# Local attention: the mask of allowed keys in 64x64 tiles, and the rotated parts of q summed on VectorE

## The chip, the cores and the metric

The kernel runs on one NeuronCore of a Trainium2 chip, as one launch. The metric is the device time of that launch in microseconds: the median of several executions. The engines of a core run independently and meet through semaphores: TensorE (PE, matrix products into PSUM), VectorE (DVE), ScalarE (ACT), GpSimd (POOL) and SyncE (SP, which issues the DMAs).

## The reference

Input x has 32 sequences of 128 tokens with 128 features. Four blocks are each added to x: a gated cross-attention, a two-layer local-attention transformer, a masked cross-attention, and a mixture of eight experts. The change touches the second block alone. What one of its two layers computes, cut to what matters:

```python
HEADS, DIM_HEAD, WINDOW, QK_SCALE = 8, 64, 64, 8.0
h = shift_token(x)
q, k, v = split(h @ wqkv)                       # 8 heads of 64
q = l2norm(q) * qs
k = l2norm(k) * ksc
q = q * cos * scale + rotate_half(q) * sin * scale      # rotary, with xpos scale
k = k * cos / scale + rotate_half(k) * sin / scale
sim = einsum(q * QK_SCALE, k)
mask = (i < j) | (i > j + WINDOW) | (j == -1)   # i: query position, j: key position
attn = softmax(where(mask, -finfo.max, sim))
x = x + (attn @ v) @ wo
h = layernorm(shift_token(x)) * lg + lb         # and a gated MLP:
a, g = split(h @ w1 + b1)
x = x + (a * gelu(g)) @ w2 + b2
```

A sequence has 128 tokens, so a query at i may see the keys i-64 to i: a band in a 128x128 square of queries and keys.

## The kernel before

The program has seven stages: a narrow attention stage, then for each of two layers a wide stage (the local attention, `wide_stage`) and a GLU stage (the MLP), then a second narrow stage, then the experts. Each stage has a `slot(i)` for each engine; `slots_in_order` interleaves the stages so that a stage's first slots overlap the last of the one before. The order of the work on every engine is this written order; semaphores do the rest. Nothing else schedules.

In the wide stage slot i works on several sequences at once, each further along the pipeline. All tensors are float32 unless said otherwise. For one sequence q, in order:

- TensorE transposes z (L1189), ScalarE copies it shifted by a token into hT (L1111, L1112), TensorE projects q and k into qk_bank (L1197, two products of 512 columns, each of which the trace shows as two passes) and v into v_bank (L1207).
- ScalarE copies qk_bank to raw (L1117) and its squares to square (L1121). GpSimd multiplies raw, with the halves of each head swapped, by the sine table into half_turn (L1074). VectorE multiplies qk_bank by the cosine table into rot (L982) and sums the squares into norms (L972); GpSimd raises these to the power -1/2 (L1091).
- The rotated vector is rot + half_turn. VectorE adds the two for k only, 512 of the 1024 columns (L990), and multiplies k by its inverse norm (L997). For q the sum is left to TensorE: transpose_qk transposes each of the four 128x128 blocks of q's rot into turn_bank and then adds the transpose of the same block of half_turn to it by accumulation (L1220, L1221). The four blocks of k need one transpose each (L1224). ScalarE copies turn_bank to qkT (L1135). The inverse norm of q is applied later, as the scale of the exponential.
- `scores` first writes the mask into score_bank, which is two PSUM banks of 512 columns, four heads each: identity (bfloat16) times band, repeated four times (L1233, one matmul of 128x512 per bank), band being 0 for allowed and -2^100 for other pairs. Then eight heads' products of 64 rows each accumulate on it (L1240; even heads use partitions 0 to 63, odd heads 64 to 127).
- VectorE takes the row maxima (L1003) and the bias (L1007), ScalarE the exponentials with their row sums (L1145, eight), GpSimd and VectorE divide (L1080, L1021), TensorE transposes the probabilities into turn_bank (L1253), VectorE copies them to probT (L1031), TensorE multiplies by the values (L1263), ScalarE copies the result (L1153), and TensorE projects it (L1273); VectorE adds that to z (L1037).

What sets the order around the change: in TensorE's slot the order is transpose_z(i), scores(i-3), transpose_prob(i-4), project_v(i-2), project_attended(i-5), times_values(i-4), transpose_qk(i-2), project_qk(i). In ScalarE's slot it is raw, attended, square, shifted tokens, v, the eight exponentials of i-3, and last the copy of qkT of i-2, for which the next slot's scores wait. In VectorE's slot the sum for k (L990) stands between the division of the second half and the row maximum.

The masks of the second narrow stage are written in the same way as the mask is after the change (L721, L772): identity blocks of 64x64 from the two halves of the partitions into the two halves of PSUM, with a second copy of the mask whose halves of rows are swapped.

## Time and profile before

| | |
|---|---|
| median of 3 runs | 1519.18 us (1515.38 to 1519.78) |
| the profiled execution | 1514.84 us, of which span 1513.1 us |
| TensorE busy, share of the span | 94% |
| VectorE busy | 70% |
| ScalarE busy | 62% |
| GpSimd busy | 45% |
| wide stage, layer 0 | about 320 to 610 us of the span |
| wide stage, layer 1 | about 693 to 992 us of the span |

All times of the trace are microseconds from the span's start. Matmuls are pipelined: the next may start long before the end shown for one, so that the distance from start to start is what one costs in a stream. In the trace's names buffer numbers are left out (w_rot_l is rot0 or rot1 of either layer), and consts_bf is the table that holds the bfloat16 identity and band. A float32 product of the trace counts twice where it passes twice; a transpose passes once. Engine PEld is TensorE loading weights. The granted clock is a share of TensorE's full 2.4 GHz.

### The profile page before, as it was taken

How to read it: one execution, taken by the hardware profiler on the slowest of the kernel's cores; microseconds unless marked ns; L12 is line 12 of the kernel's file. 1: busy time of each engine (PE TensorE's matmuls, PEld its weight loads, DVE VectorE, ACT ScalarE, POOL GpSimd, SP SyncE). 2: the span in 40 equal slices, each digit the busy share in tenths (PEclk: the TensorE clock that was granted, in tenths of full speed). 3: DMA queues.
4: the chain of work that ended last, by engine and by line, in shares of the span. 5: the costliest groups of instructions: out<-in, count | busy, mean ns of one | idle time of the engine just before them, and what ended most of it. 6: DMA issues, size and time to landing. Idle time of an engine off the chain costs nothing. (4 is left out here: it accounts for less than half of the span.)

```text
span 1513.1 us, 42222 instructions
## 1 busy us (share of the span) xinstructions
PE 1416.5 (94%) x16630; PEld 1018.5 (67%) x16630; DVE 1058.1 (70%) x2489; ACT 941.8 (62%) x2498; POOL 687.7 (45%) x840
## 2 busy tenths in 40 slices
PE   3999999969999999797999999979899999999999
PEld 2777777746777776564677777656577777766776
DVE  3677777768888887574888888857456566565665
ACT  1455555459898897334889898833365666655433
POOL 3345544459888887114788888712201111000000
PEclk9999999999999999899999999989799999999999
DMA  8100000000000000000000000020200000000000
GB/s 240 49 3 3 3 3 3 3 1 1 5 5 6 6 6 5 4 1 1 1 5 5 6 6 6 5 59 1 57 2 3 2 2 3 3 2 9 15 15 21
DMA packets 36260, 21.88 MB, mean 14 GB/s; under 512 B 13101, under 2 KB 35042, under 8 KB 35810
## 3 DMA queue, kind: packets, MB, share of 16 engines
q1 hardware_dynamic: 36066, 19.19, 4.9%
q8 instruction: 134, 2.20, 0.6%
q14 instruction: 60, 0.49, 0.1%
HBM read 12.91 MB, written 2.10 MB: 10 GB/s over the span
## 5 line engine op out<-in xcount | busy, mean ns | idle before, releaser
L1145 ACT ACTIVATE w_prob_l<-w_score_bank_l,w_bias_l,w_inv_norm_l 128x128 f32<-128x128 f32 x512 | 226.0, 470 | 5.6 <-DVE w_bias_l L1007 5.6
L301 DVE TENSOR_REDUCE n_negmax<-n_s_bank 128x8 f32<-128x1024 f32 x128 | 156.4, 1222 | 103.2 <-PE n_s_bank L727 101.7
L1074 POOL TENSOR_TENSOR w_half_turn_l<-w_raw_l,w_rot_s_l 128x256 f32<-128x256 f32 x256 | 204.8, 830 | 38.0 <-ACT w_raw_l L1117 38.0
L1091 POOL TENSOR_TENSOR w_inv_norm_l<-w_clipped_l,minus_half 128x16 f32<-128x16 f32 x64 | 204.7, 3199 | 5.7 <-ACT w_prob_l L1145 0.6
L571 ACT ACTIVATE n_prob<-n_q_bank 128x512 f32<-128x512 f32 x256 | 135.4, 600 | 87.5 <-PE n_q_bank L782 87.5
L727 PE MATMUL n_s_bank<-n_qk,n_qm 32*128 32x128 f32 x2048 | 152.2, 288 | 0.9 <-DVE n_negmax L301 0.9
L727 PEld LDWEIGHTS n_s_bank<-n_qk,n_qm 32*128 32x128 f32 x2048 | 129.0, 192 | 26.7 <-issue 15.6
L1003 DVE TENSOR_REDUCE w_negmax_l<-w_score_bank_l 128x8 f32<-128x1024 f32 x64 | 78.4, 1225 | 81.4 <-PE w_score_bank_l L1240 81.4
L1197 PE MATMUL w_qk_bank_l<-w_qkv,w_hT_l 128*128 128x512 f32 x256 | 122.9, 603 | 9.2 <-DVE w_rot_l L982 7.1
L1145 ACT ACTIVATION_READ_ACCUMULATOR w_prob_l<-w_score_bank_l,w_bias_l,w_inv_norm_l 128x1 f32 x512 | 112.2, 219 | 0.0
L1668 DVE SCALAR_TENSOR_TENSOR x_all<-x_y,x_weight,x_all 128x128 f32<-128x128 f32 x256 | 72.0, 344 | 50.8 <-PE x_y L1777 50.5
L1080 POOL TENSOR_TENSOR w_prob_l<-w_prob_l,w_inv_sum_l 128x512 f32<-128x512 f32 x64 | 66.5, 1040 | 68.6 <-DVE w_inv_sum_l L1014 68.5
L418 POOL TENSOR_SCALAR n_var_eps<-n_mv 128x8 f32<-128x8 f32 (+1 forms) x16 | 3.2, 200 | 206.6 <-DVE n_mv L287 185.2
L1777 PEld LDWEIGHTS x_y<-e_w,x_hg 128*128 128x128 f32 x576 | 76.6, 193 | 27.3 <-issue 25.7
L1715 ACT ACTIVATE x_hg<-x_hid,e_b 128x512 f32<-128x512 f32 x72 | 48.9, 687 | 71.9 <-PE x_hid L1750 71.9
L1273 PEld LDWEIGHTS w_out_bank_l<-w_o,w_attT_l 128*128 128x128 f32 x512 | 69.5, 199 | 31.5 <-issue 27.8
L982 DVE TENSOR_TENSOR w_rot_l<-w_qk_bank_l,w_rot_c_l 128x512 f32<-128x512 f32 x128 | 81.7, 677 | 6.1 <-ACT w_square_l L1121 6.1
L1240 PEld LDWEIGHTS w_score_bank_l<-w_qkT_l 64*128 64x128 f32 x1024 | 62.8, 189 | 27.1 <-issue 27.1
L1117 ACT ACTIVATE w_raw_l<-w_qk_bank_l 128x1024 f32<-128x1024 f32 x64 | 65.6, 1025 | 24.2 <-PE w_qk_bank_l L1197 24.2
L1777 PE MATMUL x_y<-e_w,x_hg 128*128 128x128 f32 x576 | 80.3, 276 | 0.0
L1263 PE MATMUL w_v_bank_l<-w_probT_l,w_value_l 128*64 128x128 f32 x1024 | 70.9, 281 | 9.9 <-DVE w_probT_l L1031 3.1
L1455 ACT ACTIVATE m_gel_l<-m_gate_l,m_b 128x512 f32<-128x512 f32 (+1 forms) x48 | 32.9, 685 | 75.3 <-PE m_gate_l L1502 74.2
(211 smaller groups left out, 3572.9 us busy)
## 6 DMA issues: line engine op xcount, KB each, us to landing
x_all<-in_x SPq DMA_DIRECT2D x4, 512.0 KB, 7.2
ctx_all<-in_ctx SPq DMA_DIRECT2D x4, 512.0 KB, 7.3
mask<-in_mask SPq DMA_DIRECT2D x4, 512.0 KB, 6.8
out<-x_all SPq DMA_DIRECT2D x8, 256.0 KB, 2.3
before<-z_all SPq DMA_DIRECT2D x16, 127.0 KB
w_qkv<-in_L_ffn_wqkv SPq DMA_DIRECT2D x2, 768.0 KB
e_w<-in_L_ffn_w SPq DMA_DIRECT2D x2, 512.0 KB
mask<-neg_mask SPq DMA_DIRECT2D x2, 512.0 KB, 5.3
```

The source lines that it names most:

```text
L301: dve.tensor_reduce(negmax[q % 2][:, 8 * half:8 * half + 8], s_bank[:, :].rearrange("p (h k) -> p h k", h=8), AX.X, ALU.max, negate=True). ...
L571: act.activation(prob[u][:, k, :, :].rearrange("p v t -> p (v t)"), q_bank[k][:, :], ACT.Exp).then_inc(s["exp_done"], 1)
L727: last = pe.matmul(s_bank[:, at:at + P], qm[u][rows32, v, :], qk[u][rows32, 1, :], start=first, stop=True, skip_group_check=True)
L982: last = dve.tensor_tensor(by_head(rot[u]), by_head(qk_bank), rot_c[:, a, :].unsqueeze(1).broadcast_to([P, WH, WD]), ALU.mult)
L1003: dve.tensor_reduce(negmax[u][:, :], score_bank[:, :].rearrange("p (h k) -> p h k", h=WH), AX.X, ALU.max, negate=True).then_inc(s["max_rea ...
L1074: last = pool.tensor_tensor(half(half_turn, t), half(raw, 1 - t), table, ALU.mult)
L1091: pool.tensor_tensor(inv_norm[u][:, :], clipped[u][:, :], g["minus_half"][:, 0:2 * WH], ALU.pow).then_inc(s["inv_norm_ready"], 1)
L1145: last = act.activation(prob[u][:, slot, :], score_bank[:, slot * P:(slot + 1) * P], ACT.Exp, scale=inv_norm[u][:, head:head + 1], bias=bi ...
L1197: last = pe.matmul(qk_bank[:, IN * a:IN * (a + 1)], hT[q % 3][:, :], wqkv[:, IN * a:IN * (a + 1)], start=True, stop=True)
L1263: last = pe.matmul(v_bank[row:row + WD, col:col + P], value[q % 3][:, h, :], probT[q % 2][:, 4 * (h % 2) + h // 2, :], start=True, stop=True)
L1668: last = dve.scalar_tensor_tensor(out=x, in0=y[k % 3][:, j, :], scalar=weight[:, GROUP * t + j, e:e + 1], in1=x, op0=ALU.mult, op1=ALU.add)
L1777: last = pe.matmul(y[k % 3][:, j, :], hg[k % 3][:, j * P:(j + 1) * P], w2[:, e, :], start=(e < E), stop=True)
```

## The change

Two edits in the wide stage, for both layers.

The first is in how the mask is written. The table of constants gets a second copy of band whose rows are rolled by 64, so that its upper and lower halves are swapped. For each of the two banks there are now two matmuls of 64x512 in place of one of 128x512. Bank 0 writes queries 0 to 63 from partitions 0 to 63 and queries 64 to 127 from partitions 64 to 127; bank 1 takes the swapped copy, so that partitions 0 to 63 write queries 64 to 127 and the other way round. The four matmuls occupy the four 64x64 quarters of TensorE's array, each once.

The second is in where rot and half_turn of q are added. VectorE's sum now covers q and k, 1024 columns in one instruction, and transpose_qk has eight plain transposes instead of twelve passes.

```diff
-for _name, _n in (("ident", P), ("pick", 4 * P), ("three", P), ("band", P), ("bias", 4 * 3 * P)):
+for _name, _n in (("ident", P), ("pick", 4 * P), ("three", P), ("band", 2 * P), ("bias", 4 * 3 * P)):
...
-        band = cb[:, CB["band"]]
+        band = cb[:, CB["band"]].rearrange("p (b k) -> p b k", b=2)
...
-            def add_sines_of_k(q):
-                u, of = q % 2, slice(IN, 2 * IN)
+            def add_sines(q):
+                u = q % 2
                 wait(dve, "turn_done", q)
                 wait(dve, "cos_done", q)
-                dve.tensor_tensor(rot[u][:, of], rot[u][:, of], half_turn[u][:, of], ALU.add).then_inc(s["added"], 1)
+                dve.tensor_tensor(rot[u][:, :], rot[u][:, :], half_turn[u][:, :], ALU.add).then_inc(s["added"], 1)
...
-                for j in range(WH // 2):
-                    at = slice(j * P, (j + 1) * P)
-                    pe.matmul(turn_bank[:, at], rot[q % 2][:, at], ident, start=True, stop=False, is_transpose=True)
-                    pe.matmul(turn_bank[:, at], half_turn[q % 2][:, at], ident, start=False, stop=True,
-                              is_transpose=True)
-                for j in range(WH // 2, WH):
+                for j in range(WH):
                     last = pe.transpose(turn_bank[:, j * P:(j + 1) * P], rot[q % 2][:, j * P:(j + 1) * P], ident)
...
                 for bank in range(2):
-                    pe.matmul(score_bank[:, 512 * bank:512 * bank + 512], identb,
-                              band.unsqueeze(1).broadcast_to([P, 4, P]), start=True, stop=False,
-                              skip_group_check=True)
+                    for i in range(2):
+                        src, dst = slice(64 * i, 64 * i + 64), slice(64 * ((i + bank) % 2), 64 * ((i + bank) % 2) + 64)
+                        pe.matmul(score_bank[dst, 512 * bank:512 * bank + 512], identb[src, src],
+                                  band[src, bank, :].unsqueeze(1).broadcast_to([64, 4, P]), start=True, stop=False,
+                                  skip_group_check=True)
...
-    cb[:, CB["band"]] = band
+    cb[:, CB["band"]] = np.concatenate([band, np.roll(band, -64, 0)], 1)
```

TensorE, one step of layer 0 in the steady part, before. The names are turn_bank, qk_bank, out_bank and score_bank of the wide stage; four pairs of L1220 and L1221 follow each other, of which the first is shown.

```order
L1263 MATMUL w_v_bank_l<-w_probT_l,w_value_l 64x128 x8
L1220 MATMUL w_turn_bank_l<-consts_f,w_rot_l 128x128
L1221 MATMUL w_turn_bank_l<-consts_f,w_half_turn_l 128x128
...
L1224 MATMUL w_turn_bank_l<-consts_f,w_rot_l 128x128 x4
L1197 MATMUL w_qk_bank_l<-w_qkv,w_hT_l 128x512 x2
L1189 MATMUL w_out_bank_l<-consts_f,z_all 128x128
L1233 MATMUL w_score_bank_l<-consts_bf 128x512 x2
L1240 MATMUL w_score_bank_l<-w_qkT_l 128x128 x8
```

And the same stretch after the change.

```order
L1260 MATMUL w_v_bank_l<-w_probT_l,w_value_l 64x128 x8
L1218 MATMUL w_turn_bank_l<-consts_f,w_rot_l 128x128 x8
L1197 MATMUL w_qk_bank_l<-w_qkv,w_hT_l 128x512 x2
L1189 MATMUL w_out_bank_l<-consts_f,z_all 128x128
L1230 MATMUL w_score_bank_l<-consts_bf 64x512 x4
L1237 MATMUL w_score_bank_l<-w_qkT_l 128x128 x8
```

The order is the same; twelve passes over turn_bank became eight, and two mask matmuls became four of half the rows.

VectorE, the same step before, from the division of the second half of the probabilities to the normalisation of k.

```order
L1021 TENSOR_TENSOR w_prob_l<-w_prob_l,w_inv_sum_l 128x512
L990 TENSOR_TENSOR w_rot_l<-w_rot_l,w_half_turn_l 128x512
L1003 TENSOR_REDUCE w_negmax_l<-w_score_bank_l 128x8
L1007 TENSOR_TENSOR w_bias_l<-w_negmax_l,w_inv_norm_l 128x8
L1031 COPY w_probT_l<-w_turn_bank_l 128x1024
L997 TENSOR_TENSOR w_rot_l<-w_rot_l,w_inv_norm_l 128x512
```

And after.

```order
L1021 TENSOR_TENSOR w_prob_l<-w_prob_l,w_inv_sum_l 128x512
L990 TENSOR_TENSOR w_rot_l<-w_rot_l,w_half_turn_l 128x1024
L1003 TENSOR_REDUCE w_negmax_l<-w_score_bank_l 128x8
L1007 TENSOR_TENSOR w_bias_l<-w_negmax_l,w_inv_norm_l 128x8
L1031 COPY w_probT_l<-w_turn_bank_l 128x1024
L997 TENSOR_TENSOR w_rot_l<-w_rot_l,w_inv_norm_l 128x512
```

Nothing changed place; the sum at L990 is twice as wide.

## Rows read from the trace of the kernel before

**Rows 1.** Timeline, one attention step (start us, us, engine, line, operation, count [idle before]): TensorE.
```profile
454.06 0.27 PE L1189 MATMUL w_out_bank_l<-consts_f,z_all 128*128 128x128 f32 x1
454.08 0.20 PEld L1233 LDWEIGHTS w_score_bank_l<-consts_bf 128*128 128x128 bf16 x2 [0.30 <-ACT w_qkT_l L1135]
454.17 0.59 PE L1233 MATMUL w_score_bank_l<-consts_bf 128*128 128x512 bf16 x2
...
454.70 1.16 PE L1240 MATMUL w_score_bank_l<-w_qkT_l 64*128 64x128 f32 x16
...
458.75 0.85 PEld L1263 LDWEIGHTS w_v_bank_l<-w_probT_l,w_value_l 128*64 128x64 f32 x16 [0.31 <-DVE w_probT_l L1031]
...
460.71 0.60 PE L1224 MATMUL w_turn_bank_l<-consts_f,w_rot_l 128*128 128x128 f32 x4
...
461.14 1.02 PE L1197 MATMUL w_qk_bank_l<-w_qkv,w_hT_l 128*128 128x512 f32 x2
```
**Rows 2.** Timeline, the same step: ScalarE.
```profile
452.97 1.06 ACT L1135 ACTIVATE w_qkT_l<-w_turn_bank_l 128x1024 f32<-128x1024 f32 x1
...
457.78 0.60 ACT L1129 ACTIVATE w_value_l<-w_v_bank_l 128x512 f32<-128x512 f32 x1 [0.66 <-PE w_v_bank_l L1207]
...
461.75 1.06 ACT L1135 ACTIVATE w_qkT_l<-w_turn_bank_l 128x1024 f32<-128x1024 f32 x1
```
**Rows 3.** Timeline, the same step: VectorE.
```profile
454.00 0.70 DVE L990 TENSOR_TENSOR w_rot_l<-w_rot_l,w_half_turn_l 128x512 f32<-128x512 f32 x1
...
455.91 1.23 DVE L1003 TENSOR_REDUCE w_negmax_l<-w_score_bank_l 128x8 f32<-128x1024 f32 x1 [1.21 <-PE w_score_bank_l L1240]
```
**Rows 4.** Timeline, VectorE, row maxima: how far the steps lie apart.
```profile
350.29 1.22 DVE L1003 TENSOR_REDUCE w_negmax_l<-w_score_bank_l 128x8 f32<-128x1024 f32 x1 [1.15 <-PE w_score_bank_l L1240]
...
596.46 1.23 DVE L1003 TENSOR_REDUCE w_negmax_l<-w_score_bank_l 128x8 f32<-128x1024 f32 x1 [1.02 <-PE w_score_bank_l L1240]
...
605.16 1.23 DVE L1003 TENSOR_REDUCE w_negmax_l<-w_score_bank_l 128x8 f32<-128x1024 f32 x1 [1.78 <-PE w_score_bank_l L1240]
...
739.66 1.22 DVE L1003 TENSOR_REDUCE w_negmax_l<-w_score_bank_l 128x8 f32<-128x1024 f32 x1 [1.21 <-PE w_score_bank_l L1240]
...
985.68 1.23 DVE L1003 TENSOR_REDUCE w_negmax_l<-w_score_bank_l 128x8 f32<-128x1024 f32 x1 [1.78 <-PE w_score_bank_l L1240]
```
**Rows 5.** Timeline, TensorE, a step at the layer's end.
```profile
594.72 0.60 PE L1233 MATMUL w_score_bank_l<-consts_bf 128*128 128x512 bf16 x2 [1.47 <-ACT w_qkT_l L1135]
```
**Rows 6.** Timeline, TensorE, masks in 64x64 tiles in the second narrow stage.
```profile
1102.66 0.40 PE L721 MATMUL n_s_bank<-neg_mask,consts_bf 64*64 64x512 bf16 x2
1102.67 0.40 PE L721 MATMUL n_s_bank<-mask,consts_bf 64*64 64x512 bf16 x2
1103.00 0.82 PE L727 MATMUL n_s_bank<-n_qk,n_qm 32*128 32x128 f32 x10
...
1112.58 0.27 PE L681 MATMUL n_x_bank<-consts_f,ctx_all 128*128 128x128 f32 x1
1112.78 0.40 PE L772 MATMUL n_q_bank<-neg_maskT,consts_bf 64*64 64x512 bf16 x2
```
**Rows 7.** Tile w_rot: duration ns min/median/max of each group.
```profile
L990 DVE TENSOR_TENSOR w_rot_l<-w_rot_l,w_half_turn_l x64: 673/701/707, 323.7 to 975.3; 128x512 f32<-128x512 f32 x64
L997 DVE TENSOR_TENSOR w_rot_l<-w_rot_l,w_inv_norm_l x64: 677/837/1133, 326.1 to 979.5; 128x512 f32<-128x512 f32 x64
```
**Rows 8.** Timeline, TensorE, first step of layer 0.
```profile
329.08 1.06 PE L1224 MATMUL w_turn_bank_l<-consts_f,w_rot_l 128*128 128x128 f32 x4
```
**Rows 9.** Windows (stretch, length, busy us (count) of PE, PEld, DVE, ACT, POOL, PEclk, DMA, GB/s).
```profile
600.00:605.00 5.00, 3.26 (x34) 2.38 (x30) 1.22 (x4) 3.85 (x14) 1.04 (x1) 1.00 0.03 6
720.00:725.00 5.00, 4.22 (x28) 3.20 (x28) 3.56 (x5) 1.95 (x7) 3.56 (x5) 0.71 0.00 0
```
**Rows 10.** Timeline, VectorE, two steps early in layer 1.
```profile
711.18 1.22 DVE L1003 TENSOR_REDUCE w_negmax_l<-w_score_bank_l 128x8 f32<-128x1024 f32 x1 [2.03 <-PE w_score_bank_l L1240]
...
721.22 1.22 DVE L1003 TENSOR_REDUCE w_negmax_l<-w_score_bank_l 128x8 f32<-128x1024 f32 x1 [1.92 <-PE w_score_bank_l L1240]
```

More of the change, by code:

```diff
@@ L1044, in slot @@
                 if within(i - 2, NSEQ):
-                    add_sines_of_k(i - 2)
+                    add_sines(i - 2)
                 if within(i - 3, NSEQ):
```

## The prediction, made before the changed kernel ran

> **What bounds the kernel now.** I read the windows by stage first: the change lies only in the two local-attention layers (about 320 to 610 us and 693 to 992 us of the span), so only their steps matter. Next the timeline of one step on each engine, then the distances between steps, then the few places where a thing like the new one already runs.
>
> The row maxima of VectorE mark the steps. In layer 0 they go from 350.29 to 605.16, which is 29 gaps in 254.87 us; in layer 1 from 739.66 to 985.68, 28 gaps in 246.02 us [rows 4]. Nearly all gaps are 8.80 us; the last three of each layer are 8.70 (596.46 to 605.16 is one) [rows 4].
>
> Two closed rings of waits share such a step, and the reader should follow both.
>
> Ring P (TensorE with VectorE): scores start 454.70, their end releases the row maximum at 455.91 [rows 1, 3], VectorE then copies probT, for which TensorE waits 0.31 before the value matmuls at 458.75; from there TensorE runs without a wait through the transposes of q and k, the q and k projection from 461.14, the transpose of z and the next mask [rows 1]. It closes in 8.80.
>
> Ring S (TensorE with ScalarE): the copy of qkT starts at 452.97 and ends at 454.03 (1.06); the mask's weights load at 454.08 (0.05 later, released by that copy); scores at 454.70 (0.62); ScalarE takes v at 457.78 (3.08), having idled 0.66 for it; then eight exponentials back to back until the next qkT at 461.75 (3.97) [rows 1, 2]. Sum 1.06 + 0.05 + 0.62 + 3.08 + 3.97 = 8.78. In the 0.62 there are 0.09 in which the mask matmul stands behind the transpose of z (weights 454.08, matmul 454.17), which belongs to ring P. So ring S by itself is about 8.70.
>
> That 8.70 can be seen. At the end of a layer there is no further z transpose and no q and k projection, so TensorE has some 1.8 us less per step (the projection from 461.14 to the z transpose one step after 454.06, 1.72, and 0.11 for that transpose) [rows 1]; it then idles 1.47 us before the mask, released by ScalarE's qkT copy [rows 5], and the gap is still 8.70 [rows 4]. Work taken off ring P alone can win 0.10 us per step and no more. This is the finding on which the forecast rests.
>
> **The change part by part.**
>
> 1. Transposes. Per step four of twelve 128x128 passes into turn_bank go. Four of them take 461.14 - 460.71 = 0.43 us from start to start of what follows [rows 1], 0.11 each. Over 64 steps this is 27 us of TensorE time. It lies in ring P only: the qkT copy that follows stands behind exponentials in ScalarE's queue anyway (transposes are over near 461.3, the copy starts at 461.75). Bounds: 0 to 0.43 a step; value 0.10, by rows 4 and 5.
>
> 2. The mask. Two 128x512 passes become four 64x512 passes in the four quarters of the array. Now the first mask matmul stands 0.53 ahead of the first score matmul (454.17 to 454.70) [rows 1]. The second narrow stage already has exactly this construction, four 64x64 bf16 tiles of 512 columns with the same quarters, banks and identity, followed by scores in row tiles: 1102.66 and 1102.67, and the scores at 1103.00, thus 0.34 [rows 6]. Gain 0.53 - 0.34 = 0.19, and this lies in both rings. Bounds: if all four passed one after another the block would be twice as long, 1.06, a loss of 0.53; nearest row 0.34, which I take. One thing differs: there the scores use 32 rows, here 64; I leave 0.05 either way for that.
>
> The Trainium skill, page "TensorEngine Tiling (Array Packing)", Gotcha 1, says that different row tiles cannot access the same PSUM bank at the same time. Each bank here is written from rows 0-63 and from rows 64-127 together, so by that rule the two of a bank would pass in turn, the block would stay 0.53, and the second rival below would be the result; the trace disagrees, with 0.34 for the same arrangement [rows 6].
>
> 3. The switch of tile shape ahead of the mask. A 128x128 transpose followed by another 128x128 matmul starts it 0.11 later (454.06 to 454.17) [rows 1]; followed by a 64x64 one, 0.20 later (1112.58 to 1112.78) [rows 6]. That is +0.09 in ring P, and nothing in ring S, where TensorE will be standing idle before the mask.
>
> 4. VectorE's sum. It goes from 512 to 1024 columns. VectorE ops over 1024 columns take about 1.23 (the row maximum), over 512 columns 0.70 [rows 3]: +0.53, or +0.70 if it simply doubles. What hides it: right behind the sum VectorE idles 1.21 us for the scores [rows 3]. VectorE is occupied 8.80 - 1.21 = 7.59 of a step, then 8.12. What is queued behind the sum is the row maximum, and the ScalarE biases and the probT copy behind that; none moves while the sum is under 0.70 + 1.21 = 1.91. For q there is no new dependence: k's normalisation already waits for the same sum. Cost 0.
>
> The page "GPSIMD Engine Reference", 1. Specifications, of the Trainium skill says that GpSimd shares its SBUF interfaces with VectorE ops that have two SBUF inputs, which the sum is, now twice as long. The trace agrees that such an op can be stretched, 677 to 1133 ns beside GpSimd's products, while the sum itself, beside GpSimd's power, ranges only over 673 to 707 [rows 7]; what the worst case would do is the third rival.
>
> 5. The table of constants grows by 128 bf16 columns, 32 KB in a load at the very start. Cost below 0.2 us; I take 0.
>
> **The sum.** Ring S: 8.70 - 0.19 = 8.51. Ring P: 8.80 - 0.43 - 0.19 + 0.09 = 8.27. ScalarE's ring ends last, the new step is 8.51, and TensorE waits some 0.24 more per step before the mask. Layer 0: 254.87 - 29 x 8.51 = 8.1. Layer 1: 246.02 - 28 x 8.51 = 7.7. Filling steps: in the first step of layer 0 the matmuls pass at 0.21 each, (1.06 - 0.42) / 3 [rows 8], and ScalarE has nothing else to do than wait for them: 4 x 0.21 = 0.8; five more filling steps give 0.10 (ring P bound) to 0.29 each, say 1.0 together. Sum 8.1 + 7.7 + 1.8 = 17.6 us. The profiled execution took 1514.84 (span 1513.1 and 1.7 around it): 1497.2. The median of the runs stands 4.3 above that execution, so I forecast 1519.18 - 17.6 = 1501.6, rounded to 1501.5.
>
> **Rivals.**
>
> Everything taken off TensorE counts (ring S is not a ring, TensorE is the busiest engine): the step becomes 8.27. 254.87 - 29 x 8.27 = 15.0, 246.02 - 28 x 8.27 = 14.5, with 2 for the filling 31.5, and 1487.7. For it: TensorE's 94% of the span. Against it: 1.47 idle and the gap still 8.70 [rows 4, 5]. Chance 0.03.
>
> The mask block stays 0.53 (the tiles of one bank pass in turn) and only the transposes count: step 8.70, 2.6 + 2.4 + 1.5 = 6.5, thus 1512.7. For it: the scores behind have another tile shape than in the row I took. Against it: 0.34 [rows 6]. Chance 0.12.
>
> Slower: VectorE becomes the bound. If the longer sum runs beside GpSimd's work as badly as the worst of k's normalisations, 1133 / 677 = 1.67 [rows 7], it takes 1.67 x 1.23 = 2.06, and VectorE's own queue needs 7.59 - 0.70 + 2.06 = 8.95 per step: +0.15 over 57 steps is +8.6, thus 1527.8. It decides from 1.91 us on. Against it: at that place GpSimd computes a power over 16 columns, and all 64 sums now lie within 673 to 707 ns [rows 7]. Chance 0.04.
>
> The clock: TensorE now idles more in each step. Early in layer 1 the granted clock of a stretch is 0.71 [rows 9], partly the lower level of 1.2 GHz, and that step took 721.22 - 711.18 = 10.04 [rows 10], 1.24 more than 8.80. If one step in four fell so, 0.31 would eat the 0.29: no change, 1519. Against it: at a layer's end, where TensorE is busy 3.26 of 5 us, the granted clock stays 1.00 [rows 9]. Chance 0.07.
>
> **How the numbers follow.** Forecast 0.74; the likeliest's own range is 1496 to 1507 (0.05 either way on the step over 57 steps is 3, the filling 1, the spread of runs 2). The range for 8 in 10 reaches on the upper side to the second rival at 1512.7 and is 1493 to 1513. What can be told from no change is 0.3%, 4.6 us. Faster takes forecast and the first two rivals, 0.88 after a little off for the unforeseen; same 0.06 (the clock); slower 0.06.
>
> **What would show it.** Right: gaps of 8.51 between row maxima all through; TensorE idle 0.2 to 0.3 in each step before the mask, released by ScalarE's qkT copy; the four mask tiles starting within some 0.02 and the scores 0.34 after them; the sum at 1.2 to 1.3 us with 0.4 idle left before the row maximum; ScalarE's idle of 0.66 before it takes v grown [rows 2]. Wrong: gaps of 8.70 and scores still 0.53 behind the mask (step 2 fell); gaps under 8.4 (ring S misread); a sum over 1.9 us, or granted clock under 1.00 inside a layer.

## The result and the profile after

The changed kernel took 1508.14 us (median of 4 runs, 1506.08 to 1509.05) beside 1517.41 us of the kernel before (4 runs on the same chip): ratio 0.9936, interval 0.9915 to 0.9958. It is faster by 0.6%, inside the range for 8 in 10 and on the side forecast, but outside the likeliest's own range (1496 to 1507), and the gain is 9.3 us where 17.6 were expected. The kernel before has one run more here than when the forecast was made, and its median is 1517.41 in place of 1519.18; the sum of 17.6 taken from 1517.41 would have given 1499.8. The first page of the profile after, busy time and share of the span by engine:

```profile
span 1507.3 us, 41966 instructions
PE 1394.3 (93%) x16502; PEld 988.1 (66%) x16502; DVE 1100.9 (73%) x2489; ACT 940.6 (62%) x2498; POOL 705.1 (47%) x840
```

TensorE has 128 matmuls fewer (256 transposes less, 128 mask tiles more), and VectorE's share rose from 70% by the longer sum. GpSimd's (45% before) rose too, although the change gives GpSimd nothing to do. That is the line to follow.

TensorE in one step of layer 0 after, the answer to [rows 1]:

```profile
448.09 0.27 PE L1189 MATMUL w_out_bank_l<-consts_f,z_all 128*128 128x128 f32 x1
448.30 0.41 PE L1230 MATMUL w_score_bank_l<-consts_bf 64*64 64x512 bf16 x4
448.64 1.16 PE L1237 MATMUL w_score_bank_l<-w_qkT_l 64*128 64x128 f32 x16
...
453.67 1.09 PE L1218 MATMUL w_turn_bank_l<-consts_f,w_rot_l 128*128 128x128 f32 x8
454.96 1.96 PE L1197 MATMUL w_qk_bank_l<-w_qkv,w_hT_l 128*128 128x512 f32 x4 [0.20 <-DVE w_rot_l L982]
456.75 0.27 PE L1189 MATMUL w_out_bank_l<-consts_f,z_all 128*128 128x128 f32 x1
456.95 0.41 PE L1230 MATMUL w_score_bank_l<-consts_bf 64*64 64x512 bf16 x4
```

The scores stand 0.34 behind the mask, as forecast, and the mask 0.20 behind the transpose of z. But the step is 8.65 to 8.67, not 8.51. ScalarE, the answer to [rows 2], whose idle time before it takes v was to grow and is 0.57 in place of 0.66:

```profile
447.03 1.06 ACT L1135 ACTIVATE w_qkT_l<-w_turn_bank_l 128x1024 f32<-128x1024 f32 x1
...
451.72 0.60 ACT L1129 ACTIVATE w_value_l<-w_v_bank_l 128x512 f32<-128x512 f32 x1 [0.57 <-PE w_v_bank_l L1207]
...
455.70 1.05 ACT L1135 ACTIVATE w_qkT_l<-w_turn_bank_l 128x1024 f32<-128x1024 f32 x1
```

VectorE, the answer to [rows 3], with the division in front and the two operations behind:

```profile
447.66 0.81 DVE L1021 TENSOR_TENSOR w_prob_l<-w_prob_l,w_inv_sum_l 128x512 f32<-128x512 f32 x1
448.39 1.21 DVE L990 TENSOR_TENSOR w_rot_l<-w_rot_l,w_half_turn_l 128x1024 f32<-128x1024 f32 x1
449.85 1.23 DVE L1003 TENSOR_REDUCE w_negmax_l<-w_score_bank_l 128x8 f32<-128x1024 f32 x1 [0.24 <-PE w_score_bank_l L1237]
451.11 0.17 DVE L1007 TENSOR_TENSOR w_bias_l<-w_negmax_l,w_inv_norm_l 128x8 f32<-128x8 f32 x1
...
452.48 1.13 DVE L997 TENSOR_TENSOR w_rot_l<-w_rot_l,w_inv_norm_l 128x512 f32<-128x512 f32 x1
```

The sum takes 1.21, right as sized. Of the 1.21 idle that was to hide it 0.24 is left (0.4 was forecast). Two things are new on this engine: k's normalisation takes 1.13 (0.83 before), and the cosines behind it now release TensorE's projection (0.20 at 454.96). GpSimd, in the same step:

```profile
448.01 0.52 POOL L1087 TENSOR_SCALAR w_clipped_l<-w_norm_l 128x16 f32<-128x16 f32 x1
448.61 3.77 POOL L1091 TENSOR_TENSOR w_inv_norm_l<-w_clipped_l,minus_half 128x16 f32<-128x16 f32 x1
452.35 3.24 POOL L1074 TENSOR_TENSOR w_half_turn_l<-w_raw_l,w_rot_s_l 128x256 f32<-128x256 f32 x4
455.54 1.05 POOL L1080 TENSOR_TENSOR w_prob_l<-w_prob_l,w_inv_sum_l 128x512 f32<-128x512 f32 x1
456.67 0.52 POOL L1087 TENSOR_SCALAR w_clipped_l<-w_norm_l 128x16 f32<-128x16 f32 x1
```

The row shows no idle time on it: 0.60 + 3.74 + 3.19 + 1.13 = 8.66 from clip to clip, start to start. In the kernel before the same clip and power read:

```profile
444.54 0.20 POOL L1087 TENSOR_SCALAR w_clipped_l<-w_norm_l 128x16 f32<-128x16 f32 x1 [0.27 <-DVE w_norm_l L972]
444.82 3.23 POOL L1091 TENSOR_TENSOR w_inv_norm_l<-w_clipped_l,minus_half 128x16 f32<-128x16 f32 x1
448.03 0.72 POOL L1074 TENSOR_TENSOR w_half_turn_l<-w_raw_l,w_rot_s_l 128x256 f32<-128x256 f32 x1
```

```profile
444.57 0.71 DVE L1021 TENSOR_TENSOR w_prob_l<-w_prob_l,w_inv_sum_l 128x512 f32<-128x512 f32 x1
...
448.38 0.39 DVE L1007 TENSOR_TENSOR w_bias_l<-w_negmax_l,w_inv_norm_l 128x8 f32<-128x8 f32 x1
...
453.36 0.71 DVE L1021 TENSOR_TENSOR w_prob_l<-w_prob_l,w_inv_sum_l 128x512 f32<-128x512 f32 x1
```

The power is not one length. Before, it was issued 0.46 before the division's end at 445.28: 3.23 - 0.46 = 2.77. After, it was issued 0.99 before the sum's end at 449.60: 3.77 - 0.99 = 2.78. So it does not begin until the VectorE instruction that runs at its issue has ended, and a sum twice as long makes it wait longer. The other way round the bias, 0.17 by itself, took 0.39 before: it waited for the first of GpSimd's products of half_turn, which ends at 448.75 (448.03 + 0.72), and the bias at 448.77. Every bias that is longer than 0.2 in the steady steps, in the kernel before and in the changed one, ends 0.02 to 0.03 behind the end of such a product.

These waits stand inside durations, so no idle time shows them, and they close a ring of VectorE and GpSimd, called G below. In the kernel before, from one division's end to the next: the power runs from 445.28 to 448.05 (2.77), the first product ends 0.70 later, the bias 0.02 after that, and from there VectorE has no idle time until the division ends at 454.07 (5.30). Together 8.79, the step. TensorE has no part in it, and what ring P has to spare is the bias's wait. That this ring binds is read from the trace; kernels 1, 2, 5 and 11 bear it out. In the changed kernel's layer 0 it runs through the normalisation of k in place of the bias, and through the sum:

```profile
452.35 0.72 POOL L1074 TENSOR_TENSOR w_half_turn_l<-w_raw_l,w_rot_s_l 128x256 f32<-128x256 f32 x1
...
457.05 1.21 DVE L990 TENSOR_TENSOR w_rot_l<-w_rot_l,w_half_turn_l 128x1024 f32<-128x1024 f32 x1
```

The sum ends at 449.60, the power 2.78 later at 452.38, the first product 0.69 later at 453.07; the normalisation, held until then, ends at 453.61 (0.54), and VectorE, with at most 0.04 between two instructions, ends the next sum at 458.26 (4.65): 8.66. GpSimd's full row is not a bound by itself, since 0.32 of the clip and 0.99 of the power are waits for VectorE.

The windows give the sum of it (columns as in [rows 9]), after and then before, each nearly all of layer 0's steps:

```profile
340.00:605.00 265.00, 250.09 (x2013) 172.57 (x2014) 249.09 (x361) 237.06 (x696) 255.55 (x212) 1.00 0.02 5
```

```profile
341.00:612.00 271.00, 261.34 (x2101) 189.41 (x2100) 226.29 (x362) 237.34 (x704) 227.75 (x208) 1.00 0.02 5
```

GpSimd is busy 96% of the stretch after and 84% before, its waits counted as busy. In layer 1 the kernel is in another rhythm: steps of 8.51 with one of 8.79 or so between. Such a step, on VectorE, GpSimd and TensorE:

```profile
860.45 0.75 DVE L1007 TENSOR_TENSOR w_bias_l<-w_negmax_l,w_inv_norm_l 128x8 f32<-128x8 f32 x1
861.12 1.21 DVE L1031 COPY w_probT_l<-w_turn_bank_l 128x1024 f32<-128x1024 f32 x1
...
869.23 0.17 DVE L1007 TENSOR_TENSOR w_bias_l<-w_negmax_l,w_inv_norm_l 128x8 f32<-128x8 f32 x1
```

```profile
856.89 2.91 POOL L1091 TENSOR_TENSOR w_inv_norm_l<-w_clipped_l,minus_half 128x16 f32<-128x16 f32 x1
859.77 1.41 POOL L1074 TENSOR_TENSOR w_half_turn_l<-w_raw_l,w_rot_s_l 128x256 f32<-128x256 f32 x2
...
869.25 0.75 POOL L1074 TENSOR_TENSOR w_half_turn_l<-w_raw_l,w_rot_s_l 128x256 f32<-128x256 f32 x1
```

```profile
857.64 0.41 PE L1230 MATMUL w_score_bank_l<-consts_bf 64*64 64x512 bf16 x4 [0.30 <-ACT w_qkT_l L1135]
...
862.39 1.09 PE L1260 MATMUL w_v_bank_l<-w_probT_l,w_value_l 128*64 128x128 f32 x16 [0.47 <-DVE w_probT_l L1031]
```

The 0.30 before the mask, released by ScalarE, is the forecast come true. The bias of 0.75 is what it lacks: issued while the second product of half_turn runs, it waits to its end, the copy of probT starts 0.58 late, and TensorE waits 0.47 for it. One step on, the bias is issued at 869.23, just ahead of the first product (869.25), and takes its 0.17: there the ring is open, and the step is 8.51.

The row maxima, to be set against [rows 4]:

```profile
354.54 1.22 DVE L1003 TENSOR_REDUCE w_negmax_l<-w_score_bank_l 128x8 f32<-128x1024 f32 x1 [0.24 <-PE w_score_bank_l L1237]
...
605.83 1.22 DVE L1003 TENSOR_REDUCE w_negmax_l<-w_score_bank_l 128x8 f32<-128x1024 f32 x1 [2.10 <-PE w_score_bank_l L1237]
...
738.64 1.22 DVE L1003 TENSOR_REDUCE w_negmax_l<-w_score_bank_l 128x8 f32<-128x1024 f32 x1 [0.32 <-PE w_score_bank_l L1237]
...
979.74 1.23 DVE L1003 TENSOR_REDUCE w_negmax_l<-w_score_bank_l 128x8 f32<-128x1024 f32 x1 [1.58 <-PE w_score_bank_l L1237]
```

Layer 0: 29 gaps in 251.29 (before 254.87). Layer 1: 28 gaps in 241.10 (before 246.02). Nothing else in the span changed by design, but the profiled execution after is 3.7 us behind before it comes to the change: the fourth row maximum of the first narrow stage is at 49.05 after and at 46.60 before, the value matmuls that end the stage's last sequence at 316.38 and 312.70. The first of these, after and before:

```profile
49.05 1.23 DVE L301 TENSOR_REDUCE n_negmax<-n_s_bank 128x8 f32<-128x1024 f32 x1 [1.27 <-PE n_s_bank L727]
```

```profile
46.60 1.23 DVE L301 TENSOR_REDUCE n_negmax<-n_s_bank 128x8 f32<-128x1024 f32 x1 [0.60 <-PE n_s_bank L727]
```

### The profile page after: what moved, and what is told of

It reads as the page before. It is cut to its first block and busy times, and to the rows that moved or that the text cites. A ratio compares the mean times of both kernels' runs of the same rounds, so it can differ in the third digit from the quotient of the medians.

```text
span 1507.3 us, 41966 instructions
## 1 busy us (share of the span) xinstructions
PE 1394.3 (93%) x16502; PEld 988.1 (66%) x16502; DVE 1100.9 (73%) x2489; ACT 940.6 (62%) x2498; POOL 705.1 (47%) x840
## 3 DMA queue, kind: packets, MB, share of 16 engines
q8 instruction: 133, 2.18, 0.6%
## 5 line engine op out<-in xcount | busy, mean ns | idle before, releaser
L1074 POOL TENSOR_TENSOR w_half_turn_l<-w_raw_l,w_rot_s_l 128x256 f32<-128x256 f32 x256 | 200.7, 815 | 38.3 <-ACT w_raw_l L1117 38.3
L1091 POOL TENSOR_TENSOR w_inv_norm_l<-w_clipped_l,minus_half 128x16 f32<-128x16 f32 x64 | 215.1, 3361 | 5.5 <-ACT w_prob_l L1145 0.3
L1197 PE MATMUL w_qk_bank_l<-w_qkv,w_hT_l 128*128 128x512 f32 x256 | 129.3, 629 | 15.5 <-DVE w_rot_l L982 13.4
L476 POOL TENSOR_TENSOR n_qk<-n_turned 128x256 f32<-128x256 f32 x32 | 23.4, 730 | 126.1 <-DVE n_turned L296 126.1
L1197 PEld LDWEIGHTS w_qk_bank_l<-w_qkv,w_hT_l 128*128 128x128 f32 x256 | 44.5, 194 | 57.3 <-issue 52.6
```

The lines of the kernel that those rows point to most:

```text
L1074: last = pool.tensor_tensor(half(half_turn, t), half(raw, 1 - t), table, ALU.mult)
L1091: pool.tensor_tensor(inv_norm[u][:, :], clipped[u][:, :], g["minus_half"][:, 0:2 * WH], ALU.pow).then_inc(s["inv_norm_ready"], 1)
L1197: last = pe.matmul(qk_bank[:, IN * a:IN * (a + 1)], hT[q % 3][:, :], wqkv[:, IN * a:IN * (a + 1)], start=True, stop=True)
```

## The experiments

**Theory.** VectorE instructions of a certain kind and GpSimd's instructions hold each other up: one issued while the other runs waits for its end. In the kernel before such a wait in the bias makes the step 8.80; in the changed kernel the longer sum holds up GpSimd's power, and the step is 8.66. **Rivals.** The 8.80 and 8.79 are plain TensorE and VectorE work; or it is VectorE's own longer queue that bounds the change. I took the theory further, to the closed ring G of VectorE and GpSimd (half_turn, bias, normalisation, norms, clip, power, half_turn), and gave it a fixed length of 8.79; the fixed length fell under the fifth kernel, the ring did not.

Steps below are distances between row maxima, in the steady part of each layer. Means are over 340 to 980 us. The kernels ran on several chips, so each is set against the kernel before on its own chip.

### 1. The mask alone

The kernel before, with band twice and the mask as in the change; the sum and the transposes stay.

```diff
-                    pe.matmul(score_bank[:, 512 * bank:512 * bank + 512], identb, ...
+                    for i in range(2):
+                        pe.matmul(score_bank[dst, 512 * bank:512 * bank + 512], identb[src, src], ...
```

> Only the mask in 64x64 tiles; q's transposes and VectorE's sum of 512 columns as before. Two rings: ring P (TensorE with VectorE) 8.80 - 0.19 + 0.09 = 8.70 us a step, ring S (TensorE with ScalarE) 8.51, so steps of 8.70, 6 us faster than before. Rival (the loss of the full change lies in the mask, for instance in the switch of tile shape): steps at 8.66 to 8.80 and the scores over 0.45 behind the mask. GpSimd's power stays 3.23 us and its clipping 0.20.

Measured: 1510.05 (before 1512.65), ratio 0.9983 (0.9968 to 0.9998). The mask-to-scores distance is 0.34 here too, but the steps are 8.79 to 8.80 in both layers, as before; only in layer 0's first steps and at the layers' ends are there some of 8.51. The 0.10 expected per step did not come: the bias has grown from 387 to 458 ns in the mean and taken it. A TensorE saving of 0.10 (0.19 less 0.09 for the change of shape) has been given back to the bias's wait: the bias is issued earlier and still ends 0.02 to 0.03 behind the same product. That is what ring G does, which has no TensorE in it, and not what a ring P of 8.80 would do.

### 2. The sum alone

The kernel before, with the sum over 1024 columns and eight plain transposes; the mask stays.

```diff
-                dve.tensor_tensor(rot[u][:, of], rot[u][:, of], half_turn[u][:, of], ALU.add)
+                dve.tensor_tensor(rot[u][:, :], rot[u][:, :], half_turn[u][:, :], ALU.add)
```

> Only the sum of q on VectorE and eight plain transposes; the mask as before. Ring P 8.80 - 0.43 = 8.37, ring S 8.70, so by the rings alone steps of 8.70, 6 us faster. Theory of exclusion (a GpSimd operation that is issued while VectorE runs one with two SBUF inputs waits for its end, and the other way round): GpSimd's power, issued inside the longer sum, shows 3.5 to 3.8 us in place of 3.23 in at least one layer, and steps of 8.66 to 8.80. Rival (the longer sum costs only its length, which its idle time hides): power stays 3.23, steps 8.70 in both layers.

Measured: 1515.47 (before 1512.65), ratio 1.0017 (1.0002 to 1.0032). Layer 0 has steps of 8.71 (bias 0.17, ring S's length), layer 1 of 8.79 to 8.80 (bias 0.66 there): ring G again, with 0.43 less on TensorE. By itself this half of the change gains nothing. It also loses at the layers' ends, where the last two steps are 9.34 and 10.38, then 9.98 and 10.28. TensorE before the mask there, and the windows:

```profile
592.90 0.60 PE L1228 MATMUL w_score_bank_l<-consts_bf 128*128 128x512 bf16 x2 [2.19 <-ACT w_qkT_l L1135]
```

```profile
590.00:595.00 5.00, 2.81 (x25) 2.10 (x23) 3.90 (x7) 3.33 (x12) 4.83 (x5) 0.88 0.04 10
595.00:600.00 5.00, 5.00 (x39) 4.06 (x36) 3.21 (x4) 1.88 (x8) 1.77 (x1) 0.78 0.08 18
```

After TensorE has idled 2.19 in a step, the granted clock is 0.88 and then 0.78, so part of the stretch is at the lower level of 1.2 GHz. Before, with 1.47 idle [rows 5], it stayed 1.00 [rows 9]. The length of one idle piece doesn't settle it alone: in the kernel before 1.74 idle at 603.4 goes with 1.00 from 600 to 605, in kernel 11 below 1.75 at 590.6 with 0.66 from 590 to 595.

### 3. The whole change, with the sum in two instructions of 512 columns

```diff
-                dve.tensor_tensor(rot[u][:, :], rot[u][:, :], half_turn[u][:, :], ALU.add).then_inc(s["added"], 1)
+                for of in (slice(0, IN), slice(IN, 2 * IN)):
+                    last = dve.tensor_tensor(rot[u][:, of], rot[u][:, of], half_turn[u][:, of], ALU.add)
+                last.then_inc(s["added"], 1)
```

> The whole change, but VectorE's sum in two instructions of 512 columns, q first. It costs VectorE some 0.1 us more per step. Theory of exclusion: a GpSimd operation waits only for the end of the current instruction, so the power falls from 3.76 to about 3.2 us, GpSimd gets idle time again, and layer 0 goes from 8.66 towards 8.51 us a step; whole kernel 3 to 6 us faster than the full change. Rival (VectorE's occupation is the bound, 94% busy in layer 0): steps 8.7 or longer, the kernel slower than the full change by 3 to 6 us.

Measured: 1504.70 (before 1512.65), ratio 0.9933 (0.9908 to 0.9959), which in the whole kernel is no better than the full change's 0.9936; the expected 3 to 6 us are not seen in it. The same work on VectorE, in two pieces, and the rhythm of 8.66 is gone: 8.51 with some 8.79 between, in both layers. The power on GpSimd, and the two sums beside it:

```profile
450.50 2.91 POOL L1093 TENSOR_TENSOR w_inv_norm_l<-w_clipped_l,minus_half 128x16 f32<-128x16 f32 x1
```

```profile
451.19 1.28 DVE L991 TENSOR_TENSOR w_rot_l<-w_rot_l,w_half_turn_l 128x512 f32<-128x512 f32 x2
```

The power is 3057 ns in the mean over both layers, against 3376 in the changed kernel. VectorE is about as full as there (244.87 of the 265 us from 340 to 605, against 249.09), so its own queue was not the bound. The layers' ends are again slow (9.12 and 9.99; 9.52 and 9.95; granted clock 0.68 from 590 to 595), and eat some 4.5 us: the 57 gaps of both layers take 493.98 here and 492.39 in the changed kernel.

### 4. A reduction of one input in place of the sum

The rotated parts are not added at all; a reduction over rot of the same length stands there.

```diff
-                dve.tensor_tensor(rot[u][:, :], rot[u][:, :], half_turn[u][:, :], ALU.add)
+                dve.tensor_reduce(unused[:, :], rot[u][:, :].rearrange("p (h r) -> p h r", r=WD), AX.X, ALU.add)
```

> The whole change, but the sum of rot and half_turn is left out (so q and k are not rotated) and in its place VectorE runs a reduction over the same 1024 columns of rot, which takes the same 1.21 us but reads one SBUF input. Theory of exclusion: GpSimd's power, issued inside it, no longer waits and shows 2.8 to 2.95 us (3.76 in the full change, 3.23 before); GpSimd is idle again for over 0.5 us a step, and both layers step at 8.51 or close to it. Rival (the length of VectorE's instruction is what counts, not its inputs): power 3.7, layer 0 at 8.66.

Measured: 1498.26 in one run. The reduction takes 1206 ns, as long as the sum; the power 2970 in the mean; steps of 8.51 in both layers, with four or five exceptions in the first half of layer 0 and two in layer 1, besides 9.22 and 9.97 at layer 1's end. What matters is thus not how long VectorE is occupied but with which kind of instruction.

### 5 and 6. Before and after without the clip

GpSimd's clip of the norms (one instruction of 128x16) is left out, in the kernel before and in the changed one; where VectorE's norms waited for the clip of two sequences earlier they now wait for its power.

```diff
-                pool.tensor_scalar(clipped[u][:, :], norm2[u][:, :], 3e38, 1e-24, ALU.min, ALU.max)
-                pool.tensor_tensor(inv_norm[u][:, :], clipped[u][:, :], ...
+                pool.tensor_tensor(inv_norm[u][:, :], norm2[u][:, :], ...
```

> The kernel before, with GpSimd's clipping of the squared norms left out (its power reads the sums directly; no norm here is near a limit). Theory of a third ring G (VectorE with GpSimd: bias, probT, normalisation, cosines, norms, clipping, power, first product of half_turn, for whose end the next bias waits; 8.79 us by the rows of before): it gets 0.28 us shorter, 8.51, and the step falls to ring S's 8.70 in both layers, some 5 us over 57 steps; the bias, 0.40 to 0.49 us long before, is 0.17. Rival (the forecast's ring P, which holds no GpSimd operation, closes at 8.80 by itself): steps stay 8.80.

Measured: 1516.40 (before 1511.34), ratio 1.0030 (1.0019 to 1.0042). Slower, with less work: steps of 8.86 and 8.87. With a fixed ring G, 0.28 shorter, I expected 8.70, and this kernel refutes that. GpSimd and VectorE there:

```profile
443.33 2.90 POOL L1088 TENSOR_TENSOR w_inv_norm_l<-w_norm_l,minus_half 128x16 f32<-128x16 f32 x1 [0.26 <-DVE w_norm_l L972]
446.19 1.42 POOL L1074 TENSOR_TENSOR w_half_turn_l<-w_raw_l,w_rot_s_l 128x256 f32<-128x256 f32 x2
...
452.19 2.90 POOL L1088 TENSOR_TENSOR w_inv_norm_l<-w_norm_l,minus_half 128x16 f32<-128x16 f32 x1 [0.26 <-DVE w_norm_l L972]
```

```profile
447.17 0.46 DVE L1007 TENSOR_TENSOR w_bias_l<-w_negmax_l,w_inv_norm_l 128x8 f32<-128x8 f32 x1
```

The power, issued 0.25 behind the division before, now stands 0.04 ahead of it (443.33 and 443.37) and takes 2.90. It no longer waits for the division, but the bias (447.17) now meets the second product, waits for its end (447.61), and takes 0.46 where it was 0.39. The ring closes again, with one product more and no division: power 2.90, two products 1.38, the bias's end 0.02 behind them at 447.63, VectorE without idle time to the end of the norms at 452.11 (4.48), and 0.08 to the next power: 8.86. GpSimd's own idle time (1.91 before the division of the first half) doesn't open it, since VectorE fills that stretch of the ring. So what binds is ring G, and its length depends on which product the bias meets.

> The whole change, with GpSimd's clipping of the squared norms left out. Theory (in layer 0 GpSimd is occupied without a gap, 3.24 + 1.05 + 0.52 + 3.76 and 0.1 between, and bounds the step at 8.66; in layer 1 ring G bounds every second step at 8.79): GpSimd gets at least 0.3 us of idle time back per step, ring G is 8.51 or less, and both layers step at 8.51 with few exceptions, whole kernel 4 to 7 us faster than the full change. Rival (VectorE's own 94% is the bound): 8.66 and 8.79 stay.

Measured: 1503.72 (before 1511.34), ratio 0.9949 (0.9936 to 0.9962). Steps alternate between 8.50 and 8.70 in both layers. The 8.66 is gone as expected, the exceptions are not: bias 394 ns in the mean.

### 7. The changed kernel once more

> The changed kernel once more. If which bound holds (8.66 everywhere, or 8.51 and 8.79 in turns) is a matter of the phase in which the engines enter a layer, the layers may come out otherwise than in the first profile: any mixture of 8.51, 8.66 and 8.79. If it belongs to the layer's code and addresses, layer 0 again steps at 8.66 and layer 1 at 8.51 with 8.79 between.

Measured: 1507.02 in one run, where the kernel before took 1511.34 (1509.84 to 1515.80): 4.3 less, so the gain of 9.3 did not show here in full. Layer 0 has 8.66 again in all steps but the last three, layer 1 again 8.51 with 8.80 in turns. So each layer fell into the same rhythm a second time. What decides it at the layer's start stays open.

### 8. Sum in two, clip on VectorE, TensorE kept busy at the layers' ends

The changed kernel with the edit of kernel 3, the clip moved from GpSimd to VectorE, and the q and k projection of a layer's last sequence repeated, unused, in two slots behind the last.

```diff
+                dve.tensor_scalar(clipped[q % 2][:, :], norm2[q % 2][:, :], 3e38, 1e-24, ALU.min, ALU.max)
...
+                if NSEQ <= i < NSEQ + 2:
+                    for a in range(2):
+                        pe.matmul(qk_bank[:, IN * a:IN * (a + 1)], hT[(NSEQ - 1) % 3][:, :], ...
```

> The whole change with three additions: the sum in two instructions of 512 columns, the clipping on VectorE instead of GpSimd (about 0.15 us there), and in the two slots after a layer's last q and k projection that product is repeated into the unused bank, so that TensorE does not stand for 2.2 us. Theory: GpSimd relieved, nearly all steps 8.51; at the layers' ends the granted clock stays 1.00 and the gaps of 9.1 and 10.0 of the kernel with the split sum become 8.5 to 8.7, which is 2 us per layer; whole kernel 1.1 to 1.5% faster than the kernel before. Rival for the clipping: VectorE, now busy over 95%, becomes the bound at 8.6 or more.

Measured: 1499.35 (before 1511.34), ratio 0.9924 (0.9910 to 0.9937), the fastest of those that leave nothing out; the changed kernel took 1507.02 on this chip. Steps: three of 8.51, then one of 8.70, in both layers; the last ones 8.51 with a granted clock of 1.00 from 590 to 600. With two unused projections a layer the loss at its end is gone.

### 9 to 12. The bias by itself

The bias is left in its place and size, computed from one input only: by a product with a constant (9 before, 10 after; the inverse norm is left out), and by a reduction over single elements of the inverse norm (11 before, 12 after; the row maximum is left out).

```diff
-                dve.tensor_tensor(bias..., negmax..., inv_norm..., ALU.mult)
+                dve.tensor_scalar(bias[u][:, :], negmax[u][:, :], 1e-4, None, ALU.mult)
...
+                dve.tensor_reduce(bias[u][:, :], inv_norm[u][:, 0:WH].rearrange(...), AX.X, ALU.max, negate=True)
```

> The kernel before, with the product that makes the softmax bias (tile bias, 128x8, VectorE, two inputs in SBUF) replaced by the product of its one input negmax with a constant; the inverse norm of q is left out of the bias. Length and place in VectorE's queue stay. Theory A (VectorE operations with two SBUF inputs wait while a GpSimd operation runs, and the wait of this one, 0.23 to 0.3 us in the kernel before, lies on the ring of TensorE and VectorE): the bias takes 0.17 us in every step, the ring of TensorE and VectorE falls from 8.80 to about 8.57, ScalarE's ring is the longer one, steps 8.70, 57 x 0.10 = 6 us less, ratio 0.996. Rival B (the 8.80 is the plain work of TensorE and VectorE, as the prediction had it, and the bias's longer time is only a symptom): steps stay at 8.80, ratio 1.000. Rival C (GpSimd holds up another operation instead, the normalisation or the sum): bias 0.17, steps 8.75 or more.

> The changed kernel, with the same replacement of the bias (the inverse norm of q left out of it). Theory A: in layer 1 the steps of 8.79 had a bias of 0.75; these go, and all steps of layer 1 are 8.51. In layer 0 the steps of 8.66 had a bias of 0.17 already and a GpSimd queue without a gap (power 3.77 behind the sum, clip 0.52 behind the division); the replacement does not touch that, so they stay at 8.66 if the layer falls into that phase again, power 3.77. Total against the changed kernel about 9 x 0.28 = 2.5 us less, near 1505. Rival B (the 8.79 come from something else than the bias's wait, as the probT copy or the exponentials): they stay in layer 1 with a bias of 0.17.

Measured: 9 took 1512.51 (before 1513.08), ratio 0.9998 (0.9983 to 1.0012), steps 8.79 to 8.80. 10 took 1508.11, ratio 0.9967 (0.9952 to 0.9981), with 8.66 in layer 0 and some 8.79 still in layer 1. Both missed, and the reason is in the row of 9 itself:

```profile
446.48 0.40 DVE L1007 TENSOR_SCALAR w_bias_l<-w_negmax_l 128x8 f32<-128x8 f32 x1
```

A product with a constant waits as the product of two inputs does; I had the kind of instruction wrong, and the pair decided nothing on the rivals. The reduction, which did not wait in kernel 4, was put in its place:

> The kernel before, with the bias product (128x8) replaced by a reduction over one element of the inverse norm (128x8 again, VectorE, same place, one input); negmax is left out of the bias. In the run with a product by a constant the replacement still took 0.40 in most steps, so that form waits for GpSimd too; a reduction did not wait, nor make GpSimd wait, where one stood in for the sum (power 2.97 in the mean). Theory A (VectorE's wait in the bias for GpSimd's running product lies on the ring of TensorE and VectorE): bias 0.17 or less in every step, steps of 8.70 in place of 8.80, about 5 us less, ratio 0.996 to 0.997. Rival B (the 8.80 is plain work of TensorE and VectorE): the bias is short and the steps stay at 8.80, ratio 1.000. Rival C (the wait only moves on to the next operation with two inputs, the normalisation behind the probT copy): normalisation near 1.0 and steps between 8.75 and 8.80.

> The changed kernel, with the same replacement (negmax left out of the bias). Theory A: no step of 8.79 in layer 1 any more, all 8.51, a quarter to a half of 28 steps by 0.28, 2 to 4 us less. In layer 0, where GpSimd's queue has no gap and the bias was 0.17 already, the steps stay at 8.66 if the layer falls into that phase. Rival B (the 8.79 have another cause): they stay in layer 1 with a short bias.

Measured: 11 took 1508.43 (before 1513.85), ratio 0.9974 (0.9963 to 0.9985). All steps from 8.70 to 8.74 in both layers, but for the first and for the layers' ends (9.22 and 10.38; 9.31), which take part of the gain. 12 took 1501.26, ratio 0.9937 (0.9916 to 0.9958); in layer 1 every step is 8.50 or 8.51 up to the last two, in layer 0 8.66 as before. VectorE in 11:

```profile
445.48 0.16 DVE L1007 TENSOR_REDUCE w_bias_l<-w_inv_norm_l 128x8 f32<-128x8 f32 x1
445.56 1.22 DVE L1029 COPY w_probT_l<-w_turn_bank_l 128x1024 f32<-128x1024 f32 x1
446.70 1.27 DVE L997 TENSOR_TENSOR w_rot_l<-w_rot_l,w_inv_norm_l 128x512 f32<-128x512 f32 x1
```

The normalisation waits now instead (1.27 here, 0.68 to 1.27), and the steps stay at ring S's length, which answers rival C. With both results the theory's first part is shown: the bias's wait is the link without which the step falls from 8.80 to ring S's 8.70 in the kernel before, and from 8.79 to 8.51 in layer 1 after. The 8.66 of layer 0 does not depend on it (12), but does on the sum's kind and length (3, 4): its ring goes through the power's wait for the sum and the normalisation.

## Why the prediction was right and wrong

Against the sum of 17.6, in the two profiled executions (1513.1 to 1507.3, 5.8 less):

| part | forecast | measured |
|---|---|---|
| steps of layer 0 (29) | -8.1 | -3.6 |
| steps of layer 1 (28) | -7.7 | -4.9 |
| filling | -1.8 | -1.5 |
| ahead of layer 0 | 0 | +3.7 |
| rest | 0 | +0.5 |

The filling is the time from the first narrow stage's last value matmuls to layer 0's first steady row maximum, and layer 1's first three steps.

- **Ring S: right.** 8.70 less 0.19 is 8.51, and 8.51 is the floor of the steady steps of every kernel with the new mask. Nothing there went below it but for 0.01.
- **Part 1, transposes: the size is right, what it buys was read too simply.** The 0.10 between 8.80 and 8.70 was put down to TensorE's work on ring P, and it was ring G. What TensorE saves lets the bias be issued earlier; a step falls to ring S's length only where it comes ahead of the product, as in layer 1's 8.51 steps. By itself the edit gains nothing (kernel 2).
- **Part 2, mask: right** (0.34, and the four tiles start within 0.01, so tiles of one bank did not pass in turn). **Part 3, change of shape: right** (0.20).
- **Part 4, "Cost 0": the step that failed.** The sum's length, 1.21, was right, and VectorE's idle time before the row maximum takes it up, since 0.24 is left. The words "what is queued behind the sum is the row maximum" looked at VectorE's queue alone. GpSimd's power, issued during the sum, waits for its end too: 3.77 in place of 3.23. So the sum is a link of ring G, which closes at 8.66 in layer 0, and the idle time that was to hide it lies outside that ring. In layer 0 it costs 26 x 0.15 = 3.9 us.
- **Ring P: its parts were right, its size not.** The 8.80 held some 0.22 of waiting in the bias (0.39 in place of 0.17). Without it ring P is 8.58, which is under ring S's 8.70: it never bound the kernel before, and 8.27 could not be had from 8.80 by subtraction. In layer 1 the wait comes back as 0.75, ten times, and costs 10 x 0.28 = 2.8 us.
- **The signs** came half true. TensorE's idle time before the mask, released by ScalarE, is there in layer 1 (0.30) and not in layer 0; the scores stand 0.34 behind the mask in both; the idle time left before the row maximum is 0.24 in layer 0.
- **That the time lies in the range is luck in part.** The range was wide for the sake of the second rival (mask block still 0.53), which did not happen, and covers a loss that the forecast had nowhere. The filling's total is luck too: layer 0 gave +0.6 and layer 1 -2.1.
- **The third rival** named the right pair of engines and the wrong victim: I asked whether GpSimd would stretch VectorE's sum ([rows 7] says no, and it was so in all but one of the 64 sums). The reverse was not asked. GpSimd's durations were in the trace of before, 3.23 for a power of which 2.78 is work.
- **The clock rival** was put inside the layer, where the granted clock stayed 1.00. It does act at the layers' ends, where I had used [rows 5, 9] as evidence against it: 0.5 us in the changed kernel (a step of 9.03, TensorE idle 1.92 and 2.18 before the masks, granted clock 0.96 from 600 to 605), more in kernels 2 and 3. With 1.47 and 1.74 idle, before, it stayed at 1.00; the change itself adds to the idle time.
- **The 3.7 us ahead of layer 0** lie before the first instruction that the change touches, other than the 32 KB more of constants, and are the spread of executions: in the second profile of the changed kernel (7) the value matmuls that stood at 316.38 start at 312.70, to the hundredth where they were before. In the runs' medians the gain is 9.3, near the sum of the layers' parts (3.6 + 4.9 + 1.5 - 0.5 = 9.5); kernel 7's single run gained 4.3 on another chip, so the gain's size is known less well than the steps.

## What to carry to other kernels

Where VectorE and GpSimd both work on SBUF, read a ring's length without its waits: the minimum of an instruction's durations against its usual one shows a wait that no idle time shows. A ring with such a wait in it has time to spare there, and the ring that binds goes through the instruction waited for; follow that one round and see if it closes in the step. Before lengthening a VectorE instruction, ask what GpSimd issues during it. Splitting it in two, or using a reduction where one does, kept the other engine's wait short here.

## What the runs showed of the hardware

- A VectorE product, sum or division with two SBUF inputs and GpSimd's instructions hold each other up: the bias takes 0.17 alone and 0.39 to 0.75 when issued during a product of half_turn, the power waits for the end of a division or sum. A product of one SBUF input with a constant (kernel 9) waits for GpSimd as well, 0.40. Reductions don't: the one of kernel 11 takes 0.16 always, and the power beside that of kernel 4 2970 ns in the mean. The copy from PSUM at L1031 keeps its 1.21 to 1.23 in every kernel. The Trainium skill, page "SBUF — State Buffer", "Terms", has such waits as a port pair of VectorE and GpSimd that is locked for the full instruction. The trace agrees on the sum against the power's start (0.99 + 2.78 = 3.77).
- It does not agree on the power: once begun, this long instruction holds up no one. Before, the sum starts at 445.21 and takes its usual 0.70 while the power runs from 444.82 to 448.05; in kernel 5 the division, issued 0.04 behind the power, takes 0.73.
- Powers that waited for nobody take 2.90 to 2.91, those that waited 2.77 to 2.78 from the end of the wait on. I can't place the 0.13.
- Less work made a kernel slower: one GpSimd instruction of 0.20 fewer, and every steady step 0.07 longer (kernel 5), because the bias came to wait for the second product instead of the first.
